# First attention block: values stationary in 32 columns, sums by a block of ones, result already turned

## The chip, the cores and the metric

The program runs on one core of a Trainium2 chip. The metric is device time in microseconds, the median over runs of the whole program. Engines are named as in the profile: PE is TensorE's matmul, PEld its weight load, DVE is VectorE, ACT is ScalarE, POOL is GpSimd, SP is SyncE (here it only issues DMAs, shown as SPq).

## The reference, cut to what matters

A tower of four layers over 64 images of 36 patches with 128 features: patch embedding, a first attention with relative positions, a gating attention, and a layer with attention and eight experts. The change touches the first attention alone. Its sequence is the 64 images, its batch the 36 patch positions, with 8 heads of 16 features:

```python
q_u, q_v = q + pos_bias_u, q + pos_bias_v
mat_ac = einsum('bhld,bhsd->bhls', q_u, k)
mat_bd = _rel_shift(einsum('bhld,xhnd->bhln', q_v, p))
attn = softmax((mat_ac + mat_bd) * hd ** -0.5, axis=-1)
out = einsum('bhls,bhsd->bhld', attn, v)
out = out.transpose(2, 0, 1, 3).reshape(L, B, E)
out = out @ out_proj_w.T + out_proj_b
```

The value vectors carry a bias of their own (the last third of `in_proj_b`, in the kernel the column `bv0`). Since a row of `attn` sums to one, that bias may be added after the weighted sum, or be sent through `out_proj_w` and added to `out_proj_b`.

## The kernel before

Three blocks run one after the other, with a barrier between them. `block0` does the embedding and the first attention, `block1` the next two attentions and the routing, `block2` the experts. Only `block0` is touched.

`block0` works on 18 tiles of 128 tokens; a tile is two patch positions of 64 images each. Every engine has its own order of stages, written out by hand. `pipeline(engine, stages, ...)` goes through 24 steps; in step c each stage works on tile c minus its lag. The first 8 steps are unrolled, steps 8 to 17 are a hardware loop whose body holds two steps (an even one and an odd one), and the rest is unrolled again. An engine goes strictly through its list, so a stage that waits holds up all that stand behind it. Buffers come in pairs, by the tile's parity.

PE's list is keys, queries, attend, embed, content, turn_x, positions, turn_o, turn_probs, values, project_out. ACT's is load_patches (a DMA), exponentials, copy_x, keep_positions, copy_o, copy_probs, copy_keys and two copies of the queries. DVE's is maxima, first_residual, reciprocals, divide, normalise2, values, embedded, second_residual, scores, normalise, bias_out. POOL computes inverse roots (root, root2) and the masked keys `kb`. SP's list is store (two DMAs of the finished tile `h2` to `hs_dram`), then shift_back: it waits for the position scores `bd`, sends them to `bd_dram`, waits until they have landed, and reads them back skewed into `bs` with two DMAs. That round trip is the relative shift. DVE's scores (L641) waits for `bs`.

The path of the attention result is this. The exponentials `ex` lie with queries in partitions; two heads at a time are turned by PE (L396) and copied by ACT to `pT` (L490), so that 128 partitions are two heads times 64 keys. `vv` holds the values of a tile copied for both halves of the partitions and masked with `half_mask`, so that a product with two heads in the contraction keeps them apart. It has 17 columns a head, the 17th being the mask itself, which gives the sum of the exponentials. `attend` (L410) loads `pT` as the stationary operand, 64 columns wide, and streams 34 columns of `vv`: 8 products. The result has queries in partitions. DVE inverts the 8 sums of a row (L621) and multiplies (L626) into `on`; PE turns `on` (`turn_o`, L438), ACT copies the turned result to `oT` and adds `bv0` (`copy_o`, L520), PE multiplies by `out_proj` (L455), DVE adds `out_b` (L652) into `att`.

Banks of PSUM are shared and handed on in a fixed cycle (`USERS`): the embedding and `out` share bank2, so embed waits until L652 has read the bank; `attend` and the turned exponentials share bank6; keys and queries, the turned `x` and the turned `o` share bank7.

Each fp32 matmul appears as two records of PE with two weight loads.

Of the kernel before, what the change touches and what calls it, by code (L numbers as in the profile page):

```python
# [28 lines left out]
P = 128  # L29
# [182 lines left out]
def block0(nc, ctx, sem, banks, bank01, W, col, row, w, w1, cols, bias_rows, patches, weights, weights1,  # L212
# [4 lines left out]
    def pair(name, shape, dt=F32):  # L217
# [16 lines left out]
    kS0 = pair("kS0", [P, P])  # L234
    kb = pair("kb", [P, HALF, P])
    in_half = sb("in_half", [P, HALF])
    vv = pair("vv", [P, 2, HEADS, HD + 1])
    pos_p = sb("pos_p", [P, REL])
    pb = sb("pb", [P, HALF, REL])
    bias_u = sb("bias_u", [P, 1])  # L240
# [4 lines left out]
    less = pair("less", [P, HEADS])  # L245
    ex = pair("ex", [P, HEADS * IMAGES])
    pT = pair("pT", [P, 4 * P])
    rs = pair("rs", [P, HEADS])
    on = pair("on", [P, HEADS, HD])
    oT = pair("oT", [P, P])  # L250
    st2 = pair("st2", [P, 6])
    mv2 = pair("mv2", [P, 2])
# [8 lines left out]
    patch_in = [sem("patch_in_even"), sem("patch_in_odd")]  # L261
    tok_in = sem("tok_in")
    half_pow_set = sem("half_pow_set")
    ones_set = sem("ones_set")
    half_mask_set = sem("half_mask_set")
    content_begun = sem("content_begun")
    biases_made = sem("biases_made")
# [26 lines left out]
    pT_copied = sem("pT_copied")  # L294
    pv_done = sem("pv_done")
    sums_inverted = sem("sums_inverted")
    attn_normal = sem("attn_normal")
    oT_done = sem("oT_done")
    oT_copied = sem("oT_copied")
    proj_done = sem("proj_done")  # L300
    att_biased = sem("att_biased")
    mv2_done = sem("mv2_done")
# [9 lines left out]
        "bank2": [("embed", 1, h_ready), ("out", 6, att_biased)],  # L312
        "bank3": [("v", 3, vv_made)],
        "bank01": [("content", 4, scores_added)],
        "bank6": [("attend", 6, attn_normal), ("probs", 5, pT_copied)],
        "bank7": [("kq", 3, qu_copied), ("x", 2, xT_copied), ("o", 6, oT_copied)],
        "bank45": [("positions", 3, bd_copied)],
    }
    AT = {user: bank for name, bank in (("bank2", banks[2]), ("bank3", banks[3]), ("bank6", banks[5][:, 0, :]), ("bank7", banks[5][:, 1, :]))
# [46 lines left out]
    def _(pe):  # L366
        pe.wait_ge(tok_in, 16)

        def embed(t):
            if isinstance(t.n, int) and t.n == 1:  # L370

                pe.wait_ge(weights_in, 48)
                nc.tensor.matmul(BD[:, 0, 0:REL], W("pos_w"), W("pos"), start=True, stop=True).then_inc(pos_projected, 1)
            pe.wait_ge(patch_in[t.par], 16 * (t.half + 1))
            bank_read(pe, "embed", t)
            for c in range(CHUNKS):
                mm = nc.tensor.matmul(AT["embed"][:, 0:P], patch[t.par][:, c * P:(c + 1) * P],  # L377
                                      W("tok", c * P, (c + 1) * P), start=(c == 0), stop=(c == CHUNKS - 1))
            mm.then_inc(tok_done, 1)
# [22 lines left out]
            nc.tensor.transpose(AT["x"][:, 0:P], xn[t.par][:, :], W("ident")).then_inc(xT_done, 1)  # L402

        def attend(t):
            done(pe, pT_copied, t)
            done(pe, vv_made, t)
            bank_read(pe, "attend", t)
            for s in range(2):
                for g in range(4):
                    mm = nc.tensor.matmul(  # L410
                        AT["attend"][s * IMAGES:(s + 1) * IMAGES, g * 34:(g + 1) * 34],
                        pT[t.par][:, g * P + s * IMAGES:g * P + (s + 1) * IMAGES],
                        vv[t.par][:, s, 2 * g:2 * g + 2, :].rearrange("p h d -> p (h d)"), start=True, stop=True)
            mm.then_inc(pv_done, 1)

        def queries(t):
# [15 lines left out]
                                      start=True, stop=True)  # L432
            mm.then_inc(v_done, 1)

        def turn_o(t):
            done(pe, attn_normal, t)
            bank_read(pe, "o", t)
            nc.tensor.transpose(AT["o"][:, 0:P], on[t.par][:, :, :].rearrange("p h d -> p (h d)"), W("ident"))\  # L438
              .then_inc(oT_done, 1)

        def positions(t):
            done(pe, qv_copied, t)
            if isinstance(t.n, int) and t.n == 0:
# [6 lines left out]
            mm.then_inc(bd_done, 1)  # L450

        def project_out(t):
            done(pe, oT_copied, t)
            bank_read(pe, "out", t)
            nc.tensor.matmul(AT["out"][:, 0:P], oT[t.par][:, :], W("out_proj"), start=True, stop=True)\  # L455
              .then_inc(proj_done, 1)

        pipeline(pe, [(keys, 3), (queries, 3), (attend, 6), (embed, 1), (content, 4),
                      (turn_x, 2), (positions, 3), (turn_o, 6), (turn_probs, 5), (values, 3),
                      (project_out, 6)], TILES, *LOOP)  # L460

    @block.scalar
    def _(act):
# [49 lines left out]
            reused(act, kb_made, t)  # L513
            nc.scalar.activation(kS0[t.par][:, :], AT["kq"][:, 0:P], ACT.Identity, bias=col("bk0")).then_inc(k_copied, 1)

        def copy_o(t):
            done(act, oT_done, t)
            reused(act, proj_done, t)

            nc.scalar.activation(oT[t.par][:, :], AT["o"][:, 0:P], ACT.Identity, bias=col("bv0")).then_inc(oT_copied, 1)  # L520

        pipeline(act, [(load_patches, 0), (copy_positions, 2), (exponentials, 5), (copy_x, 2), (keep_positions, 3),
                       (copy_o, 6), (copy_probs, 5), (copy_keys, 2), (queries(qv, bias_v, bd_done, qv_copied), 2),
                       (queries(qu, bias_u, ac_done, qu_copied), 2)], TILES, *LOOP)

    @block.gpsimd
    def _(pool):
        nc.gpsimd.memset(half_pow[:, :], -0.5).then_inc(half_pow_set, 1)
        nc.gpsimd.memset(eps[:, :], EPS).then_inc(half_pow_set, 1)
        for p in range(2):  # L530
            nc.gpsimd.memset(vv[p][:, :, :, :], 0.0).then_inc(ones_set, 1)
        pool.wait_ge(half_pow_set, 2)

        def root(t):
            pool.wait_ge(mv_done, t.n + 1)
            after(pool, xn_done, t.n - 1)
            nc.gpsimd.tensor_tensor(ve[t.par][:, :], mv[t.par][:, 1:2], eps[:, :], ALU.add).then_inc(ve_done, 1)
            pool.wait_ge(ve_done, t.n + 1)
            nc.gpsimd.tensor_tensor(rstd[t.par][:, :], ve[t.par][:, :], half_pow[:, :], ALU.pow).then_inc(rstd_done, 1)

        def root2(t):
            pool.wait_ge(mv2_done, t.n + 1)
            after(pool, nrm_done, t.n - 1)
            nc.gpsimd.tensor_tensor(ve2[t.par][:, :], mv2[t.par][:, 1:2], eps[:, :], ALU.add).then_inc(ve2_done, 1)
            pool.wait_ge(ve2_done, t.n + 1)
            nc.gpsimd.tensor_tensor(rstd2[t.par][:, :], ve2[t.par][:, :], half_pow[:, :], ALU.pow)\
              .then_inc(rstd2_done, 1)

        def keys(t):

            if isinstance(t.n, int) and t.n < W1_PARTS:

                part = slice(t.n * WIDTH_W1 // W1_PARTS, (t.n + 1) * WIDTH_W1 // W1_PARTS)
                pool.dma_start(w1[:, part], weights1[:, part]).then_inc(weights1_in, 16)
            if isinstance(t.n, int) and t.n == W1_PARTS:
# [12 lines left out]
        pipeline(pool, [(root, 0), (keys, 2), (root2, 5)], TILES, *LOOP)  # L568

    @block.vector  # L570
    def _(dve):
        dve.wait_ge(weights_in, 48)
        dve.wait_ge(ones_set, 2)
        for p in range(2):

            for s in range(2):
                nc.vector.tensor_copy(vv[p][:, s, :, HD:HD + 1].rearrange("p h o -> p (h o)"), W("half_mask"))\
                  .then_inc(ones_set, 1)
        nc.vector.tensor_tensor(in_half[:, :], W("head_mask", 0, HALF), W("head_mask", HALF, HEADS), ALU.add)\
          .then_inc(half_mask_set, 1)  # L580
        dve.wait_ge(half_mask_set, 1)
# [13 lines left out]
        def normalise(t):  # L595
# [3 lines left out]
                                    ALU.subtract, ALU.mult).then_inc(xn_done, 1)  # L599
            if isinstance(t.n, int) and t.n == 0:  # L600

                dve.wait_ge(pos_projected, 2)
                nc.vector.tensor_tensor(pb[:, :, :], over(pos_p[:, :], 1, HALF, [P, HALF, REL]),
                                        over(in_half[:, :], 2, REL, [P, HALF, REL]), ALU.mult).then_inc(pos_ready, 1)
# [9 lines left out]
            after(dve, stored[t.par], 32 * t.half)  # L614
            nc.vector.tensor_tensor(h2[t.par][:, :], h0[:, t.n, :], nrm[t.par][:, :], ALU.add).then_inc(h2_ready, 1)

        o = AT["attend"][:, 0:HEADS * (HD + 1)].rearrange("p (h d) -> p h d", h=HEADS)

        def reciprocals(t):
            done(dve, pv_done, t)  # L620
            nc.vector.reciprocal(rs[t.par][:, :], o[:, :, HD]).then_inc(sums_inverted, 1)  # L621

        def divide(t):
            done(dve, sums_inverted, t)
            reused(dve, oT_done, t)
            nc.vector.tensor_tensor(on[t.par][:, :, :], o[:, :, 0:HD], over(rs[t.par][:, :], 2, HD, [P, HEADS, HD]),  # L626
                                    ALU.mult).then_inc(attn_normal, 1)

        def values(t):
            done(dve, v_done, t)  # L630
# [1 line left out]
            shape = [P, 2, HEADS, HD]  # L632
            v = AT["v"][:, 0:2 * P].rearrange("p (s h d) -> p s h d", s=2, h=HEADS)
            mask = W("half_mask").unsqueeze(1).unsqueeze(3).broadcast_to(shape)
            nc.vector.tensor_tensor(vv[t.par][:, :, :, 0:HD], v, mask, ALU.mult).then_inc(vv_made, 1)

        def scores(t):
            dve.wait_ge(bd_back[t.par], 32 * (t.half + 1))
# [10 lines left out]

        def bias_out(t):  # L650
            done(dve, proj_done, t)
            nc.vector.tensor_tensor(att[t.par][:, :], AT["out"][:, 0:P], row("out_b"), ALU.add).then_inc(att_biased, 1)  # L652

        def first_residual(t):
            done(dve, att_biased, t)
# [895 lines left out]
```

## Time and profile before

| what | value |
|---|---|
| median of 3 runs | 502.32 us (501.13 to 502.49) |
| the profiled execution | 505.72 us, its span 503.9 us |
| PE busy | 396.4 us, 79% |
| PEld busy | 317.1 us, 63% |
| ACT busy | 306.4 us, 61% |
| DVE busy | 281.3 us, 56% |
| POOL busy | 194.5 us, 39% |
| mean granted clock of TensorE | 0.864 |
| last instruction of `block0` on DVE | starts at 156.43 us |

The shares are means over the whole span. `block0` takes roughly the first 157 us of it. The profiled execution is 3.4 us above the median of the timed runs, and 1.8 us of it lie outside the span.

### The profile page before, as it was taken

How to read it: one execution, taken by the hardware profiler on the slowest of the kernel's cores; microseconds unless marked ns; L12 is line 12 of the kernel's file. 1: busy time of each engine (PE TensorE's matmuls, PEld its weight loads, DVE VectorE, ACT ScalarE, POOL GpSimd, SP SyncE). 2: the span in 40 equal slices, each digit the busy share in tenths (PEclk: the TensorE clock that was granted, in tenths of full speed). 3: DMA queues.
4: the chain of work that ended last, by engine and by line, in shares of the span. 5: the costliest groups of instructions: out<-in, count | busy, mean ns of one | idle time of the engine just before them, and what ended most of it. 6: DMA issues, size and time to landing. Idle time of an engine off the chain costs nothing. (4 is left out here: it accounts for less than half of the span.)

```text
span 503.9 us, 12093 instructions
## 1 busy us (share of the span) xinstructions
PE 396.4 (79%) x2998; PEld 317.1 (63%) x2999; DVE 281.3 (56%) x1008; ACT 306.4 (61%) x1016; POOL 194.5 (39%) x378
## 2 busy tenths in 40 slices
PE   4788999999851688999999999999998300199991
PEld 3546667666540466778788788777867200099991
DVE  2345566666563345687877877878664430035551
ACT  1456757767740244789888888888876200067770
POOL 1424523333211232345444454454432047424452
PEclk9979989999965555799999999999999555589997
DMA  5667565654421980000000000000000012233330
GB/s 179 200 173 217 152 191 178 177 185 139 119 77 33 356 358 6 5 8 18 10 16 13 9 18 9 13 13 9 18 11 23 9 44 89 72 75 94 94 90 27
DMA packets 45777, 44.45 MB, mean 88 GB/s; under 512 B 22904, under 2 KB 39116, under 8 KB 45424
## 3 DMA queue, kind: packets, MB, share of 16 engines
q1 hardware_dynamic: 40448, 31.33, 21.2%
q10 hardware_dynamic: 2592, 7.08, 4.4%
q0 software_dynamic: 2704, 5.65, 3.8%
q8 instruction: 14, 0.23, 0.2%
q14 instruction: 19, 0.16, 0.1%
HBM read 27.05 MB, written 17.90 MB: 89 GB/s over the span
## 5 line engine op out<-in xcount | busy, mean ns | idle before, releaser
L483 ACT ACTIVATE ex<-s,less 128x64 f32<-128x64 f32 x144 | 36.3, 337 | 16.5 <-DVE less L647 15.6
L977 ACT ACTIVATE ex<-bank,less 108x108 f32<-108x108 f32 x176 | 44.5, 361 | 0.4 <-DVE less L1186 0.4
L809 POOL TENSOR_TENSOR rstd<-ve,pow_col 108x1 f32<-108x1 f32 x66 | 39.2, 594 | 5.2
L806 POOL TENSOR_TENSOR ve<-mv,eps_ 108x1 f32<-108x1 f32 x66 | 13.1, 199 | 66.8 <-DVE mv L1067 66.8
L1282 POOL DMA_INDIRECT out<-res,to x25 | 24.1, 962 | 38.4 <-DVE res L1459 26.3
L377 PE MATMUL bank<-w,patch 128*128 128x128 f32 x216 | 31.2, 299 | 9.4 <-DMA patch<-patches 6.3
L912 PE MATMUL bank<-v,pT 108*108 108x68 f32 x352 | 37.4, 259 | 0.7 <-ACT pT L1002 0.7
L1370 ACT ACTIVATE hT<-bank,first_w 128x128 f32<-128x128 f32 x100 | 28.6, 369 | 14.2 <-PE bank L1331 8.1
L912 PEld LDWEIGHTS bank<-v,pT 108*108 108x108 f32 x352 | 35.1, 175 | 1.4 <-ACT pT L1002 0.9
L1363 ACT ACTIVATE t2T<-bank,cols 128x128 f32<-128x128 f32 x25 | 11.7, 468 | 38.3 <-PE bank L1324 38.2
L1324 PE MATMUL bank<-w,nt 128*128 128x128 f32 x25 | 7.4, 295 | 35.0 <-DMA nt<-sorted_dram 34.9
L827 POOL TENSOR_TENSOR kb<-kS,in_half 128x432 f32<-128x432 f32 x22 | 20.0, 907 | 38.0 <-ACT kS L996 38.0
L377 PEld LDWEIGHTS bank<-w,patch 128*128 128x128 f32 x216 | 27.9, 207 | 10.1 <-DMA w<-weights 5.4
L641 DVE TENSOR_TENSOR s<-bank,bs 128x512 f32<-128x512 f32 x18 | 12.5, 692 | 36.8 <-DMA bs<-bd_dram 36.8
L1443 DVE COPY first_w<-W_sb 128x516 f32 x25 | 10.9, 435 | 35.7 <-ACT hT L1370 33.6
L1331 PE MATMUL bank<-t2T,first_w 128*128 128x128 f32 x200 | 29.2, 292 | 0.0
L1275 POOL DMA_INDIRECT sorted_dram<-sent,slot x22 | 21.6, 982 | 19.6 <-issue 19.6
L986 ACT ACTIVATE relu<-bank,cols 128x108 f32<-128x108 f32 x44 | 15.5, 352 | 22.3 <-PE bank L851 22.2
L1346 PE MATMUL bank<-W_sb,hT 128*128 x200 | 28.1, 285 | 0.4 <-ACT hT L1370 0.4
L1088 DVE SCALAR_TENSOR_TENSOR mixb<-gate,mix 128x108 f32<-128x108 f32 x44 | 12.9, 293 | 25.6 <-POOL mix L817 19.0
L1331 PEld LDWEIGHTS bank<-t2T,first_w 128*128 128x128 f32 x200 | 26.0, 203 | 1.8 <-issue 1.4
L1324 PEld LDWEIGHTS bank<-w,nt 128*128 128x128 f32 x25 | 3.8, 153 | 35.3 <-issue 35.0
(204 smaller groups left out, 1201.8 us busy)
## 6 DMA issues: line engine op xcount, KB each, us to landing
bd_dram<-bd SPq DMA_DIRECT2D x18, 508.0 KB, 2.8
patch<-patches ACTq DMA_DIRECT2D x18, 384.0 KB, 3.2
bs<-bd_dram SPq DMA_DIRECT2D x36, 128.0 KB, 3.2
sorted_dram<-empty SPq DMA_DIRECT2D x1, 3225.0 KB, 16.2
W_sb<-W SPq DMA_DIRECT2D x1, 2064.0 KB, 18.0
W_sb<-W SPq DMA_DIRECT2D x1, 2048.0 KB, 22.0
rest<-sorted_dram SPq DMA_DIRECT2D x25, 65.0 KB
nt<-sorted_dram SPq DMA_DIRECT2D x25, 64.0 KB
```

Source lines behind the costliest of these rows:

```text
L377: mm = nc.tensor.matmul(AT["embed"][:, 0:P], patch[t.par][:, c * P:(c + 1) * P], W("tok", c * P, (c + 1) * P), start=(c == 0), stop=(c == ...
L483: e = nc.scalar.activation(ex[t.par][:, h * IMAGES:(h + 1) * IMAGES], s1[t.par][:, h, :], ACT.Exp, bias=less[t.par][:, h:h + 1])
L809: nc.gpsimd.tensor_tensor(rstd[t.par][:, :], ve[t.par][:, :], pow_col[0:G, :], ALU.pow)\
L827: nc.gpsimd.tensor_tensor(kb[t.par][:, :, :], over(kS[t.par][:, :], 1, HALF, [P, HALF, G]), over(in_half1[:, :], 2, G, [P, HALF, G]), ALU. ...
L912: mm = nc.tensor.matmul(T[0:G, b, at:at + FOUR], pT[t.par][:, h, :], v17[t.par][:, b * HALF:(b + 1) * HALF, :].rearrange("p h d -> p (h d) ...
L977: e = nc.scalar.activation(ex[t.par][:, h, :], S[0:G, h // HALF, (h % HALF) * G:(h % HALF + 1) * G], ACT.Exp, bias=less[t.par][:, h:h + 1])
L986: nc.scalar.activation(relu[t.par][:, :], at[:, 0:G], ACT.Relu, bias=col(f"tb{k}"))
L1275: pool.indirect_dma_start(out=sorted_dram, out_offset=bass.IndirectOffsetOnAxis(ap=slot[0:rows, g:g + 1], axis=0), in_=sent[0:rows, g, :], ...
L1282: pool.indirect_dma_start(out=out, out_offset=bass.IndirectOffsetOnAxis(ap=to[t.par][:, 0:1], axis=0), in_=res[t.par][:, :], in_offset=Non ...
L1331: mm = nc.tensor.matmul(HT[t.par][:, c * P:(c + 1) * P], first_w[t.par][:, c * P:(c + 1) * P], tT[t.par][:, :], start=True, stop=True)
L1346: mm = nc.tensor.matmul(YB[t.par][:, 0:P], hT[t.par][:, c * P:(c + 1) * P], W2_sb[:, bass.ds(e * FF + c * P, P)], start=(c == 0), stop=(c ...
L1370: g = nc.scalar.activation(hT[t.par][:, c * P:(c + 1) * P], HT[t.par][:, c * P:(c + 1) * P], ACT.Gelu_apprx_tanh, bias=first_w[t.par][:, F ...
```

## The change

`attend` exchanges its operands. `vv` is now the stationary operand, two heads of 16 values in 32 columns, and `pT` is streamed, 64 columns at a time. The four pairs of heads write to four groups of 32 partitions. The result therefore has features in partitions, as `out_proj` wants them. Four more products, with a stationary block of 32 columns (`half_ones`, ones for the head that a column belongs to) stream 128 columns of `pT` and leave the sum of each head in all its 16 partitions, so the sums stand in a tile of 128x128 beside the result. DVE inverts that tile and multiplies directly into `oT`. `turn_o` and `copy_o` are gone, and with them the 17th column of `vv`. The value bias is sent through `out_proj` once, near the start, and joins `out_b` in `out_bias`.

```diff
-    vv = pair("vv", [P, 2, HEADS, HD + 1])
+    vv = pair("vv", [P, 2, HEADS, HD])
+    half_ones = sb("half_ones", [P, 2, HD])
+    bvb0 = sb("bvb0", [P, P])
+    out_bias = sb("out_bias", [P, P])
-    rs = pair("rs", [P, HEADS])
-    on = pair("on", [P, HEADS, HD])
+    rs = pair("rs", [P, P])
...
-        "bank6": [("attend", 6, attn_normal), ("probs", 5, pT_copied)],
-        "bank7": [("kq", 3, qu_copied), ("x", 2, xT_copied), ("o", 6, oT_copied)],
+        "bank6": [("attend", 6, oT_made), ("probs", 5, pT_copied)],
+        "bank7": [("kq", 3, qu_copied), ("x", 2, xT_copied)],
...  (PE, embed of tile 1, behind the matmul of L373)
+                pe.wait_ge(bv_spread0, 1)
+                nc.tensor.matmul(BD[:, 1, 0:P], bvb0[:, :], W("out_proj"), start=True, stop=True).then_inc(bias_moved, 1)
...  (PE, attend)
             for s in range(2):
                 for g in range(4):
-                    mm = nc.tensor.matmul(
-                        AT["attend"][s * IMAGES:(s + 1) * IMAGES, g * 34:(g + 1) * 34],
-                        pT[t.par][:, g * P + s * IMAGES:g * P + (s + 1) * IMAGES],
-                        vv[t.par][:, s, 2 * g:2 * g + 2, :].rearrange("p h d -> p (h d)"), start=True, stop=True)
+                    nc.tensor.matmul(AT["attend"][2 * g * HD:2 * (g + 1) * HD, s * IMAGES:(s + 1) * IMAGES],
+                                     vv[t.par][:, s, 2 * g:2 * g + 2, :].rearrange("p h d -> p (h d)"),
+                                     pT[t.par][:, g * P + s * IMAGES:g * P + (s + 1) * IMAGES], start=True, stop=True)
+            for g in range(4):
+                mm = nc.tensor.matmul(AT["attend"][2 * g * HD:2 * (g + 1) * HD, P:2 * P],
+                                      half_ones[:, :, :].rearrange("p h d -> p (h d)"), pT[t.par][:, g * P:(g + 1) * P],
+                                      start=True, stop=True)
             mm.then_inc(pv_done, 1)
-        def turn_o(t):            (PE: removed, with its place in the list)
-        def copy_o(t):            (ACT: removed, with its place in the list)
...  (PE, project_out)
-            done(pe, oT_copied, t)
+            done(pe, oT_made, t)
...  (POOL, start: two memsets of vv removed; DVE, start:)
-            for s in range(2):
-                nc.vector.tensor_copy(vv[p][:, s, :, HD:HD + 1].rearrange("p h o -> p (h o)"), W("half_mask"))\
-                  .then_inc(ones_set, 1)
+        nc.vector.tensor_copy(bvb0[:, :], col("bv0").broadcast_to([P, P])).then_inc(bv_spread0, 1)
+        nc.vector.tensor_copy(half_ones[:, :, :], over(W("half_mask", 0, 2), 2, HD, [P, 2, HD])).then_inc(half_ones_set, 1)
...  (DVE, normalise of tile 0, ahead of pb)
+                dve.wait_ge(bias_moved, 1)
+                nc.vector.tensor_tensor(out_bias[:, :], BD[:, 1, 0:P], row("out_b"), ALU.add).then_inc(bias_made, 1)
+                dve.wait_ge(bias_made, 1)
...  (DVE, reciprocals and divide)
-            nc.vector.reciprocal(rs[t.par][:, :], o[:, :, HD]).then_inc(sums_inverted, 1)
+            nc.vector.reciprocal(rs[t.par][:, :], AT["attend"][:, P:2 * P]).then_inc(sums_inverted, 1)
-            nc.vector.tensor_tensor(on[t.par][:, :, :], o[:, :, 0:HD], over(rs[t.par][:, :], 2, HD, [P, HEADS, HD]),
-                                    ALU.mult).then_inc(attn_normal, 1)
+            nc.vector.tensor_tensor(oT[t.par][:, :], AT["attend"][:, 0:P], rs[t.par][:, :], ALU.mult).then_inc(oT_made, 1)
...  (DVE, bias_out)
-            nc.vector.tensor_tensor(att[t.par][:, :], AT["out"][:, 0:P], row("out_b"), ALU.add).then_inc(att_biased, 1)
+            nc.vector.tensor_tensor(att[t.par][:, :], AT["out"][:, 0:P], out_bias[:, :], ALU.add).then_inc(att_biased, 1)
```

## Rows read from the trace of the kernel before

**Rows 1.** Seven steps of the loop (window, busy time and records by engine, clock, DMA).

```profile
71.90:120.10 48.20, 45.38 (x395) 32.70 (x393) 31.77 (x107) 34.88 (x106) 17.45 (x35) 1.00 0.59 177
```

**Rows 2.** Who waited for whom, 40 to 130 us: total, times, longest.

```profile
PE bank L455 <- ACT oT L520: 4.0, 12, 0.4
...
PE bank L377 <- DVE att L652: 2.6, 2, 1.3
```

**Rows 3.** PE in order of time: start, length, instructions merged by line.

```profile
63.92 2.90 PE L377 MATMUL bank<-w,patch 128*128 128x128 f32 x12 [1.26 <-DVE att L652]
...
102.91 0.33 PE L438 MATMUL bank<-w,on 128*128 128x128 f32 x1
103.07 0.60 PE L396 MATMUL bank<-w,ex 128*128 128x128 f32 x4
...
104.51 0.48 PE L455 MATMUL bank<-w,oT 128*128 128x128 f32 x2 [0.39 <-ACT oT L520]
...
105.73 0.91 PE L410 MATMUL bank<-vv,pT 128*64 128x34 f32 x16
106.57 1.60 PE L377 MATMUL bank<-w,patch 128*128 128x128 f32 x12
...
108.11 0.66 PE L388 MATMUL bank<-kb,qu 64*64 64x256 f32 x8
108.70 0.33 PE L402 MATMUL bank<-w,xn 128*128 128x128 f32 x1
```

**Rows 4.** ACT in order of time: the copy that L455 waits for.

```profile
104.02 0.36 ACT L520 ACTIVATE oT<-bank,cols 128x128 f32<-128x128 f32 x1
```

**Rows 5.** SP's DMA queue in order of time: start and length of issuing.

```profile
103.25 1.25 SPq L360 DMA_DIRECT2D hs_dram<-h  x2
104.61 0.52 SPq L347 DMA_DIRECT2D bd_dram<-bd  x1
107.44 1.31 SPq L354 DMA_DIRECT2D bs<-bd_dram  x2
109.68 1.26 SPq L360 DMA_DIRECT2D hs_dram<-h  x2
111.25 0.33 SPq L347 DMA_DIRECT2D bd_dram<-bd  x1
```

**Rows 6.** DVE in order of time over the same steps.

```profile
100.20 0.21 DVE L621 RECIPROCAL rs<-bank 128x8 f32<-128x8 f32 x1
100.44 0.29 DVE L626 TENSOR_TENSOR on<-bank,rs 128x128 f32<-128x128 f32 x1
101.30 0.34 DVE L609 TENSOR_SCALAR nrm<-h,mv,rstd 128x128 f32 x1 [0.56 <-POOL rstd L546]
...
102.77 0.29 DVE L615 TENSOR_TENSOR h<-h,nrm 128x128 f32<-128x128 f32 x1
...
105.03 0.29 DVE L652 TENSOR_TENSOR att<-bank,bias_rows 128x128 f32<-128x128 f32 x1 [0.15 <-PE bank L455]
...
111.11 0.69 DVE L641 TENSOR_TENSOR s<-bank,bs 128x512 f32<-128x512 f32 x1 [1.62 <-DMA bs<-bd_dram]
...
116.45 0.29 DVE L615 TENSOR_TENSOR h<-h,nrm 128x128 f32<-128x128 f32 x1
```

**Rows 7.** Reciprocals of DVE by shape, whole span: busy us, mean ns of one.

```profile
L1165 DVE RECIPROCAL grec<-gsum 108x1 f32<-108x1 f32 x22 | 3.6, 164 | 0.8
L621 DVE RECIPROCAL rs<-bank 128x8 f32<-128x8 f32 x18 | 3.5, 194 | 1.5 <-PE bank L410 1.5
...
L1403 DVE RECIPROCAL sent<-esum 108x22 f32<-108x22 f32 x1 | 0.3, 293 | 0.0
```

**Rows 8.** The last tile, all engines in order of time.

```profile
149.98 1.49 PE L410 MATMUL bank<-vv,pT 128*64 128x34 f32 x16 [0.35 <-ACT pT L490]
...
151.51 0.21 DVE L621 RECIPROCAL rs<-bank 128x8 f32<-128x8 f32 x1 [0.60 <-PE bank L410]
...
153.04 0.80 PE L455 MATMUL bank<-w,oT 128*128 128x128 f32 x2 [0.46 <-ACT oT L520]
```

More of the change, by code:

```diff
@@ L263, in block0 @@
     half_pow_set = sem("half_pow_set")
-    ones_set = sem("ones_set")
+    half_ones_set = sem("half_ones_set")
+    bv_spread0 = sem("bv_spread0")
+    bias_moved = sem("bias_moved")
+    bias_made = sem("bias_made")
     half_mask_set = sem("half_mask_set")
@@ L296, in block0 @@
     sums_inverted = sem("sums_inverted")
-    attn_normal = sem("attn_normal")
-    oT_done = sem("oT_done")
-    oT_copied = sem("oT_copied")
+    oT_made = sem("oT_made0")
     proj_done = sem("proj_done")
@@ L407, in attend @@
             bank_read(pe, "attend", t)
+            if isinstance(t.n, int) and t.n == 0:
+                pe.wait_ge(half_ones_set, 1)
             for s in range(2):
                 for g in range(4):
-                    mm = nc.tensor.matmul(
-                        AT["attend"][s * IMAGES:(s + 1) * IMAGES, g * 34:(g + 1) * 34],
-                        pT[t.par][:, g * P + s * IMAGES:g * P + (s + 1) * IMAGES],
-                        vv[t.par][:, s, 2 * g:2 * g + 2, :].rearrange("p h d -> p (h d)"), start=True, stop=True)
+                    nc.tensor.matmul(AT["attend"][2 * g * HD:2 * (g + 1) * HD, s * IMAGES:(s + 1) * IMAGES],
[5 more added lines that the diff above has]
+                                      start=True, stop=True)
             mm.then_inc(pv_done, 1)
@@ L433, in values @@
             mm.then_inc(v_done, 1)
[L435 to L439, printed above, removed]
         def positions(t):
@@ L458, in _ @@
         pipeline(pe, [(keys, 3), (queries, 3), (attend, 6), (embed, 1), (content, 4),
-                      (turn_x, 2), (positions, 3), (turn_o, 6), (turn_probs, 5), (values, 3),
+                      (turn_x, 2), (positions, 3), (turn_probs, 5), (values, 3),
                       (project_out, 6)], TILES, *LOOP)
@@ L514, in copy_keys @@
             nc.scalar.activation(kS0[t.par][:, :], AT["kq"][:, 0:P], ACT.Identity, bias=col("bk0")).then_inc(k_copied, 1)
[L516 to L520, printed above, removed]
         pipeline(act, [(load_patches, 0), (copy_positions, 2), (exponentials, 5), (copy_x, 2), (keep_positions, 3),
-                       (copy_o, 6), (copy_probs, 5), (copy_keys, 2), (queries(qv, bias_v, bd_done, qv_copied), 2),
+                       (copy_probs, 5), (copy_keys, 2), (queries(qv, bias_v, bd_done, qv_copied), 2),
                        (queries(qu, bias_u, ac_done, qu_copied), 2)], TILES, *LOOP)
@@ L529, in _ @@
         nc.gpsimd.memset(eps[:, :], EPS).then_inc(half_pow_set, 1)
-        for p in range(2):
-            nc.gpsimd.memset(vv[p][:, :, :, :], 0.0).then_inc(ones_set, 1)
         pool.wait_ge(half_pow_set, 2)
@@ L572, in _ @@
         dve.wait_ge(weights_in, 48)
-        dve.wait_ge(ones_set, 2)
-        for p in range(2):
-            for s in range(2):
-                nc.vector.tensor_copy(vv[p][:, s, :, HD:HD + 1].rearrange("p h o -> p (h o)"), W("half_mask"))\
-                  .then_inc(ones_set, 1)
+        nc.vector.tensor_copy(bvb0[:, :], col("bv0").broadcast_to([P, P])).then_inc(bv_spread0, 1)
+        nc.vector.tensor_copy(half_ones[:, :, :], over(W("half_mask", 0, 2), 2, HD, [P, 2, HD])).then_inc(half_ones_set, 1)
         nc.vector.tensor_tensor(in_half[:, :], W("head_mask", 0, HALF), W("head_mask", HALF, HEADS), ALU.add)\
@@ L615, in second_residual @@
             nc.vector.tensor_tensor(h2[t.par][:, :], h0[:, t.n, :], nrm[t.par][:, :], ALU.add).then_inc(h2_ready, 1)
-        o = AT["attend"][:, 0:HEADS * (HD + 1)].rearrange("p (h d) -> p h d", h=HEADS)
         def reciprocals(t):
             done(dve, pv_done, t)
-            nc.vector.reciprocal(rs[t.par][:, :], o[:, :, HD]).then_inc(sums_inverted, 1)
+            nc.vector.reciprocal(rs[t.par][:, :], AT["attend"][:, P:2 * P]).then_inc(sums_inverted, 1)
         def divide(t):
             done(dve, sums_inverted, t)
-            reused(dve, oT_done, t)
-            nc.vector.tensor_tensor(on[t.par][:, :, :], o[:, :, 0:HD], over(rs[t.par][:, :], 2, HD, [P, HEADS, HD]),
-                                    ALU.mult).then_inc(attn_normal, 1)
+            reused(dve, proj_done, t)
+            nc.vector.tensor_tensor(oT[t.par][:, :], AT["attend"][:, 0:P], rs[t.par][:, :], ALU.mult).then_inc(oT_made, 1)
         def values(t):
@@ L634, in values @@
             mask = W("half_mask").unsqueeze(1).unsqueeze(3).broadcast_to(shape)
-            nc.vector.tensor_tensor(vv[t.par][:, :, :, 0:HD], v, mask, ALU.mult).then_inc(vv_made, 1)
+            nc.vector.tensor_tensor(vv[t.par][:, :, :, :], v, mask, ALU.mult).then_inc(vv_made, 1)
         def scores(t):
```

## Prediction

> **What bounds the kernel now.** I read the busy times of stretches first, then the list of waits, then the timelines of PE, SP, DVE and ACT over the same four steps. The reader is to see that two things run at one pace in this block.
>
> One is PE. From the embedding at 71.90 to the one seven steps later PE is busy 45.38 of 48.20 us, a step of 6.89 us, at the full granted clock [rows 1]. It waits about a third of a microsecond in each step, ahead of `project_out`, for ACT's copy of `oT`: 4.0 us in 12 waits [rows 2], 0.39 in the step shown [rows 3], the copy having begun at 104.02 [rows 4]. By this view alone PE is the bound, and all that leaves PE is gained.
>
> The other is a ring that PE's busy share does not show. Take a tile pair's even member: DVE starts `h2` (L615) at 102.77; SP issues its store at 103.25, which takes it 1.25; only then can SP issue `bd` to memory, at 104.61; it waits for it to land and issues the way back at 107.44 [rows 5]; DVE, idle 1.62 us until then, starts `scores` at 111.11 and reaches its next even `h2` at 116.45 [rows 6]. That is 13.68 us around, and two of PE's steps are 13.77. Nothing in it waits for PE or ACT by any listed wait. So SP, the round trip and DVE's own list fill two steps already. In the odd steps the ring has some air: the store is issued at 109.68 and done 1.26 later, at 110.94, but `bd` goes out at 111.25, 0.2 later than right behind it [rows 5], because ACT has it ready no sooner; and L652 waits 0.15 for PE [rows 6].
>
> **The change part by part.**
>
> *Attend on PE.* Now 16 records take 0.84 us from their start to the embedding's, 52 ns each, for 64 columns loaded and 34 streamed [rows 3]. After, 16 records load 32 and stream 64, 96 columns for 98: the same 52 ns. The 8 records of sums load 32 and stream 128. The embedding's 12 records (128 loaded, 128 streamed) take 1.54 us, 128 ns each [rows 3]; between 98 columns at 52 and 256 at 128, 160 columns come to 82 ns. Going one after another: 0.84 + 8 x 0.082 = 1.50 us. The lower bound comes from `content`, whose neighbouring products use disjoint parts of the array: 320 columns a record would be 159 ns on that line, and 8 records take 0.59 us, 74 each [rows 3], a ratio of 0.47. With that ratio attend takes 0.70. I take 1.15 between the two, since content's records are long and these short: +0.3 us a step, ends -0.14 and +0.66.
>
> The Trainium skill, TensorEngine Tiling (Array Packing), section Theoretical Speedup, lets a dimension of at most 32 go up to four times as fast; by that attend would be 1.50 / 4 = 0.38, an estimate from the page's factor, and PE's step half a microsecond shorter than mine. The same page, section Instruction Overhead, says that a product with few streamed columns has a floor of about 60 cycles and speaks against that factor here. No row of this trace has 32-column tiles.
>
> *Turn_o and the wait.* `turn_o` holds PE from 102.91 to 103.07, 0.16 us [rows 3]. `project_out` waits now for DVE's divide, which ends long before, so its 0.31 to 0.39 of waiting goes [rows 2, 3]. PE's step: 6.89 - 0.16 - 0.35 + 0.3 = 6.68 us, ends 6.24 and 7.04.
>
> *ACT.* It loses 0.36 us a step [rows 4]. The copy of `bd`, which is what SP wants, stands ahead of it in ACT's list and gains nothing from that; `pT` comes 0.25 earlier and waits for PE anyway. Worth nothing, covered by ACT's idle time.
>
> *The reciprocal on DVE.* From 8 elements a partition it becomes 128. The rows have 1, 8 and 22 elements: 164, 194 and 293 ns [rows 7]. From 1 to 22 the slope is 6.1 ns an element, from 8 to 22 it is 7.1. At 128 that gives 0.94 and 1.04 us. I take 0.98, five times what it was. The next lines follow 0.24 and then about 0.2 behind (reciprocal at 100.20, divide at 100.44) [rows 6], so normalise2 could start at 100.20 + 0.98 + 0.03 + 0.21 = 101.42, where it starts at 101.30 today after 0.56 us of waiting for POOL's root. The wait hides all but 0.12 us (0.08 to 0.18). Without that cover it would be 0.78. Queued behind it are values, embedded and second_residual, so `h2` and SP's store are 0.12 later, on the ring. The even ring becomes 13.68 + 0.12 = 13.80: a step of 6.9, what it is.
>
> The Trainium skill, VectorE: DVE Perf Modes, says that the reciprocal runs by an iterated divide with a repeat count of 8. The slope of the rows is below that if the count means eight cycles an element. At that reading it would be 8.3 ns an element, an estimate from the page's count and about 1.2 us for the instruction.
>
> *The start.* DVE's four small copies become two, at the same cost. PE has one more product (two records, about 0.3 us, as L455) while it waits for tile 0's sum. DVE gets an addition of 128x128 (0.29, as L626 [rows 6]) and a wait on itself ahead of `pb`. That puts normalise of tile 1 up to 0.4 later. The turn of `x` and the positions of tile 0 stand behind it on PE, and the first round trip behind those: +0.4 (0 to 0.5).
>
> *The end.* For the last tile everything is in series: attend at 149.98 takes 1.49 at the lower clock level, reciprocal at 151.51, project_out at 153.04 [rows 8]. After: attend +0.4 (ends -0.2, +1.0, twice the loop's values less what is hidden by the pipeline), reciprocal +0.78, and the turn and the copy go: project_out followed divide's start (0.24 behind the reciprocal) by 1.29 and will follow it by about 0.35, -0.94. Sum +0.25.
>
> **The sum**, in the last tile's path: start +0.4; the first attend stands ahead of a position product on PE before the ring rules, +0.3; seven turns of the ring at +0.12, +0.8; the odd steps' air of 0.2 + 0.15 is used up, seven turns of which the first few count until the odd `scores` meets DVE's even work, -1.3; the end +0.25. Together +0.45 us. The profiled execution of 505.72 (span 503.9) would become 506.2, and the median, 3.4 below it, 502.8. The stall moves: PE no longer waits at L455 but ahead of the embedding, for L652 to free bank2, about 0.2 us a step.
>
> **The rivals.**
>
> *PE is the bound and the ring gives way* (0.21). For it: PE is busy 94% of the window [rows 1], and the ring's landings differ, 2.7 to 2.8 out in the rows, so a change of phase against the patch loads could shorten it. Against it: no slack in the even turn. It gives 0.21 a step over 14 steps, -2.9, with start and end +0.65: 500.1. With attend at 0.70 and a ring that follows, 494.
>
> *The products do not run side by side, and PE becomes slower* (0.12). If attend costs over 0.84 + 0.16 + 0.35 = 1.35 us, PE's step is above today's. At 1.50 it is 7.04, 0.15 a step over 14, +2.1, and the end +1.0 for its +0.4: 505.7. For it: the records are short. Against it: content's overlap.
>
> *The reciprocal is dearer* (0.09). At 1.2 us, 0.22 more in each of seven turns and at the end, +1.8: 504.6. Against it: the slopes of rows 7. It is the page's reading above.
>
> *PE's clock falls* (0.09). PE waited for L652 twice, 2.6 us in all [rows 2], and after one of these waits the embedding took 2.90 us where 1.60 is usual (at 63.92 and 106.57) [rows 3]. With 0.2 us more of idle time at that place, the other wait may end the same way: 1.3 us for each, two of them +2.6: 505.4.
>
> *My forecast* (0.49): the ring keeps the pace.
>
> **How the numbers follow.** About 0.3%, 1.5 us, is what a measurement of this kernel can tell from no change. The forecast lies within it, but landings of `bd` and `bs` that change by 0.2 would add or take 1.4 over seven turns, so I leave some of it to both signs. Faster is the first rival: 0.21. Slower are the other three, 0.30. Same is the rest, 0.49. The forecast's own range is 501.0 to 504.4. The whole range goes to the rivals' times and half the landing term beyond: 499.4 to 506.2.
>
> **What would show it.** The loop's step in the changed profile: 6.9 if the ring rules, 6.7 or less if PE does. The reciprocal of 128x128 near 0.98 us. Attend's 24 records between 0.70 and 1.50 us. The wait at L455 gone and one ahead of the embedding in its place. SP sending `bd` right behind the store in odd steps too. If instead SP waits for ACT's `bd` in all steps, PE was the bound and I am wrong on the ring; if the loop's step is over 7.0 with PE never waiting, attend is what I undervalued.

## The result, and the profile after

| | median | runs | lowest to highest |
|---|---|---|---|
| before | 503.06 us | 10 | 501.13 to 507.83 |
| after | 511.57 us | 10 | 505.47 to 516.01 |

The ratio is 1.0117 (95% interval 1.0069 to 1.0165): 1.2% slower, some 6 us. It is smaller than that of the two medians, because it leaves out runs that lie far above the fastest of their kernel. I had forecast 502.8 and a range up to 506.2. The changed kernel also scatters more: over 10 us from run to run, where before has 7.

The page of the profiled execution, its span and first busy times:

```profile
span 510.8 us, 12290 instructions
...
PE 385.3 (75%) x3126; PEld 304.7 (60%) x3127; DVE 293.2 (57%) x1007; ACT 302.8 (59%) x998; POOL 193.8 (38%) x376
```

PE has 11 us less work, ACT 4 us less, DVE 12 us more. DVE's last `h2` of this block starts at 167.54, where it started at 156.43: the block is 11.1 us longer. The later blocks are untouched, and in this profile 4 us shorter; over the profiles of this study, from the first load of the second block to the end of the span, they take 338 to 347 us. So this block is compared by stages, and whole kernels by their ratios.

What PE did, in order of time (start, length, instructions merged by line), to be held against [rows 3]:

```profile
67.36 0.43 PE L418 MATMUL bank<-pT,vv 128*32 128x64 f32 x16
67.58 0.43 PE L422 MATMUL bank<-pT,half_ones 128*32 128x128 f32 x8
67.94 1.60 PE L382 MATMUL bank<-w,patch 128*128 128x128 f32 x12
...
73.22 0.43 PE L418 MATMUL bank<-pT,vv 128*32 128x64 f32 x16
...
86.70 0.43 PE L418 MATMUL bank<-pT,vv 128*32 128x64 f32 x16
...
91.08 2.45 PE L382 MATMUL bank<-w,patch 128*128 128x128 f32 x12 [3.73 <-DVE att L645]
```

The new attend takes 0.58 us from its start to the embedding's, in place of 0.84. Between the attends of 67.36 and 73.22, with no wait in it, a step of PE is 5.86 us, a whole microsecond less than the 6.89 of [rows 1]. Then PE stands 3.73 us ahead of an embedding.

Who waited for whom, 40 to 130 us (total, times, longest), to be held against [rows 2]:

```profile
DVE s L634 <- DMA bs<-bd_dram: 26.9, 11, 6.6
...
PE bank L382 <- DVE att L645: 19.3, 8, 6.1
```

The wait for ACT's copy of `oT` is gone, and one ahead of the embedding has come in its place, as predicted. But it is 19.3 us where I had 0.2 a step. What PE waits for is L645, which stands behind `scores` on DVE, and `scores` waits for `bs`, up to 6.6 us. SP's queue over four steps, to be held against [rows 5], and ACT's queue with the patch load:

```profile
66.75 0.33 SPq L350 DMA_DIRECT2D bd_dram<-bd  x1
69.44 1.31 SPq L357 DMA_DIRECT2D bs<-bd_dram  x2
...
72.94 0.52 SPq L350 DMA_DIRECT2D bd_dram<-bd  x1
76.28 1.31 SPq L357 DMA_DIRECT2D bs<-bd_dram  x2
...
80.08 0.52 SPq L350 DMA_DIRECT2D bd_dram<-bd  x1
84.93 1.31 SPq L357 DMA_DIRECT2D bs<-bd_dram  x2
...
88.17 0.52 SPq L350 DMA_DIRECT2D bd_dram<-bd  x1
92.55 1.31 SPq L357 DMA_DIRECT2D bs<-bd_dram  x2
```

```profile
67.94 0.34 ACTq L471 DMA_DIRECT2D patch<-patches  x1
...
73.51 0.34 ACTq L471 DMA_DIRECT2D patch<-patches  x1
...
80.22 0.34 ACTq L471 DMA_DIRECT2D patch<-patches  x1
...
86.99 0.37 ACTq L471 DMA_DIRECT2D patch<-patches  x1
```

Read the two together. Against the issue of `bd`, the patch load comes at +1.19, +0.57, +0.14 and -1.18 us, and `bd` needs 2.7, 3.3, 4.9 and 4.4 us until the way back is issued. In the kernel before `bd` went at 104.61 and the load at 106.45, +1.84, and it needed 2.83 [rows 5]. PE creeps ahead step by step, the load with it, until it lands on `bd`; the long round trip then stops PE, the distance is reset, and the same four steps begin again (the issues of `bd` at 97.24, 103.42, 110.70 and 118.54 in the changed kernel have the distances +1.17, +0.57, +0.14 and -1.56).

In the long trips the DMA engines do not carry less, they have two transfers to carry. Windows from the issue of `bd` to that of the way back, of the kernel before (columns as in [rows 1]; the last two are the DMA engines' busy share and GB/s):

```profile
104.61:107.44 2.83, 2.73 (x29) 2.38 (x30) 2.27 (x8) 1.60 (x6) 0.65 (x3) 1.00 0.52 198
```

and of the changed kernel:

```profile
66.75:69.44 2.69, 2.62 (x41) 2.16 (x40) 2.40 (x6) 2.31 (x8) 0.62 (x2) 1.00 0.69 232
80.08:84.93 4.85, 3.73 (x34) 2.14 (x27) 4.44 (x13) 2.77 (x11) 0.94 (x3) 1.00 0.63 197
88.17:92.55 4.38, 1.47 (x9) 1.50 (x10) 2.62 (x8) 0.90 (x4) 0.04 (x1) 0.89 0.72 229
```

The rate lies between 197 and 232 GB/s and is not tied to the length of the trip. The short windows carry 560 and 624 KB, little more than the 508 KB of `bd`; the long ones carry 955 and 1003 KB, enough for `bd` and the 384 KB of patches. The Trainium skill, Trainium Kernel Development and Optimization, section Key Constraints, says that DMAs issued from the queues of SP, ACT and POOL run on the same 16 engines and interleave; the trace agrees.

### The profile page after: what moved, and what is told of

It is laid out like the page before. It is cut to its first block and busy times, and to the rows that moved or that the text cites. A ratio compares the mean times of both kernels' runs of the same rounds, so it can differ in the third digit from the quotient of the medians.

```text
span 510.8 us, 12290 instructions
## 1 busy us (share of the span) xinstructions
PE 385.3 (75%) x3126; PEld 304.7 (60%) x3127; DVE 293.2 (57%) x1007; ACT 302.8 (59%) x998; POOL 193.8 (38%) x376
## 5 line engine op out<-in xcount | busy, mean ns | idle before, releaser
L382 PE MATMUL bank<-w,patch 128*128 128x128 f32 x216 | 33.1, 311 | 26.1 <-DVE att L645 19.3
L382 PEld LDWEIGHTS bank<-w,patch 128*128 128x128 f32 x216 | 29.7, 218 | 29.0 <-issue 17.8
L1268 POOL DMA_INDIRECT sorted_dram<-sent,slot x22 | 21.6, 982 | 19.3 <-issue 19.3
L541 POOL TENSOR_TENSOR ve<-mv,eps 128x1 f32<-128x1 f32 x18 | 3.4, 191 | 65.0 <-DVE mv L654 65.0
```

The costliest lines, as they stand in the source:

```text
L1268: pool.indirect_dma_start(out=sorted_dram, out_offset=bass.IndirectOffsetOnAxis(ap=slot[0:rows, g:g + 1], axis=0), in_=sent[0:rows, g, :], ...
```

## The experiments

Each was timed in rounds with the kernel before on the same chip; the ratio is to that. Theory A: the change lets PE run ahead, ACT's patch load follows PE, and falls onto the round trip of `bd`, which holds DVE and then PE. Theory B: the reciprocal of 128 columns lengthens DVE's part. Theory C: the clock.

**The load later, in the changed kernel.**

```diff
-        pipeline(act, [(load_patches, 0), (copy_positions, 2), (exponentials, 5), (copy_x, 2), ...
+        pipeline(act, [(copy_positions, 2), (exponentials, 5), (load_patches, 0), (copy_x, 2), ...
```

> The changed kernel with the patch load issued behind the exponentials in ACT's list instead of ahead of them, about 2 us later in a step. Theory A (the patch load, now early against the copy of bd to memory, stretches SP's round trip): bd lands in about 2.8 us again instead of 4.2 in the median, the stalls of 4 to 6 us ahead of the embedding go, and the time falls by 6 us or more below the changed kernel, to 498 to 504. Theory B (the longer reciprocal on DVE lengthens the ring by itself): no change, 508 to 512. Theory C (the clock that falls in the waits): only the stalls matter, as in A, but with bd's landing unchanged.

Measured: 498.96 us, ratio 0.9947 (0.9919 to 0.9975). One move of a DMA takes 1.7% off the changed kernel and puts it below the kernel before. `bd` and the load in the DMA list, 40 to 130 us (count, size, median us from issue to landing), of the changed kernel:

```profile
bd_dram<-bd SPq DMA_DIRECT2D x11, 508.0 KB, 4.2
patch<-patches ACTq DMA_DIRECT2D x11, 384.0 KB, 4.3
```

and with the late load:

```profile
bd_dram<-bd SPq DMA_DIRECT2D x13, 508.0 KB, 2.8
patch<-patches ACTq DMA_DIRECT2D x10, 384.0 KB, 3.2
```

PE in the same kernel, three embeddings in a row:

```profile
67.53 1.57 PE L382 MATMUL bank<-w,patch 128*128 128x128 f32 x12 [0.99 <-DVE att L645]
74.38 1.60 PE L382 MATMUL bank<-w,patch 128*128 128x128 f32 x12 [0.94 <-DVE att L645]
81.30 1.57 PE L382 MATMUL bank<-w,patch 128*128 128x128 f32 x12 [0.99 <-DVE att L645]
```

From 59 us on the patch load comes 2.0 to 2.5 us behind `bd`. That is a step of 6.9 us with PE waiting a microsecond in each: the picture of the prediction, in which the ring of store, round trip and DVE keeps the pace. SP sends `bd` right behind the store in every step there. C falls as the cause, since `bd`'s landing has moved.

**The load earlier, in the kernel before.**

```diff
-        pipeline(act, [(load_patches, 0), (copy_positions, 2), ...
-                       (copy_o, 6), (copy_probs, 5), (copy_keys, 2), ...
+        act.dma_start(patch[0][:, :], patches[0]).then_inc(patch_in[0], 16)
+        pipeline(act, [(copy_positions, 2), ...
+                       (copy_o, 6), (copy_probs, 5), (load_patches, -1), (copy_keys, 2), ...
```

> The kernel before with the patch load issued ahead of the copy of the keys in ACT's list, 1 to 1.5 us earlier in a step (ACT's loop ends one turn earlier and the last two steps are written out, to keep the index in range). Theory A: bd's landing rises towards 4 us and the kernel gets slower by 3 to 9 us, 505 to 512. Theory B: no change beyond 1 us.

Measured: 517.41 us, ratio 1.0274 (1.0227 to 1.0322), above what I expected. The loss can be given to the kernel before without any part of the change. SP's queue and ACT's, of the profiled execution (524.5 us, above this kernel's median):

```profile
78.62 0.33 SPq L347 DMA_DIRECT2D bd_dram<-bd  x1
83.46 1.31 SPq L354 DMA_DIRECT2D bs<-bd_dram  x2
```

```profile
78.32 0.34 ACTq L466 DMA_DIRECT2D patch<-patches  x1
```

The load goes out 0.3 us ahead of `bd`, and `bd` needs 4.8 us.

**The reciprocal out of the changed kernel.**

```diff
-            nc.vector.reciprocal(rs[t.par][:, :], AT["attend"][:, P:2 * P]).then_inc(sums_inverted, 1)
+            nc.vector.tensor_copy(rs[t.par][:, :], AT["attend"][:, P:2 * P]).then_inc(sums_inverted, 1)
```

> The changed kernel with the reciprocal of the sums replaced by a copy of the same shape, so the result of the attention is multiplied by the sums and not divided. It shortens DVE's instruction from 0.94 to about 0.29 us. Theory B: the ring loses what the reciprocal cost it and the time falls to that of the kernel before or below, 500 to 503. Theory A: the reciprocal is mostly hidden behind the wait for POOL's root; the time falls by 1 to 2 us at the end of the block and in the ring, 508 to 510, with the same stalls.

Measured: 507.52 us, ratio 1.0110 (1.0064 to 1.0156). The interval is nearly that of the change itself. This kernel leaves out the division, multiplying by the sums instead. A shorter instruction on DVE does not bring the time back, and `bd` still lands in 4.2 us in the median. B falls as the main cause.

**The long reciprocal into the kernel before.**

```diff
-            nc.vector.reciprocal(rs[t.par][:, :], o[:, :, HD]).then_inc(sums_inverted, 1)
+            nc.vector.reciprocal(rs[t.par][:, :, :], o[:, :, :]).then_inc(sums_inverted, 1)
...  (rs is made larger, and the divide reads its 17th column)
```

> The kernel before with the reciprocal taken of all 136 columns of the attention result instead of the 8 sums; nothing else changes and the result is the same. Theory B: the ring lengthens by most of the added 0.75 us a step, over 505 and up to 512. Theory A and the prediction: 0.1 to 0.2 us in each turn of the ring and 0.8 at the end, 503.5 to 505.5, with bd landing in 2.8 us as before.

Measured: 503.68 us, ratio 1.0050 (1.0024 to 1.0076), 2.5 us by the ratio, inside the prediction's band. `bd` lands in 3.2 us there in the median, not 2.8: from 69.61 on every second patch load follows `bd` by only 0.55 us, and that round trip needs 3.40 us where the others need 2.82. How the 2.5 us divide between this and the longer instruction is not shown.

**The load later, in the kernel before** (the same edit as the first).

> The kernel before with the patch load issued behind the exponentials in ACT's list. It tells what the change is worth where the patch load is out of the way in both. Theory A: the kernel before had its load in a good phase already, so little is left to gain: 499.5 to 502.5, and the change with the late load stays 0.5 to 2 us below it. Rival (a late load is good for any of them by more than that, and the change itself is worth nothing or less): 498 or below.

Measured: 498.17 us, ratio 0.9943 (0.9918 to 0.9969). I had expected 499.5 at the least and the changed twin below it. The kernel before didn't have its load at a good distance throughout either: at 54.31 and 62.06 the load followed `bd` by 0.74 and 0.43 us and the trips took 4.12 and 3.50; in this run the trips at 53.31 and 61.08, with the load 2.92 and 2.12 behind, took 3.63 and 2.84. And with the load out of the way in both, 0.9943 and 0.9947, the change is worth nothing that these runs can tell.

**More work for PE, in the changed kernel.**

```diff
-            for s in range(2):
+            for s in (0, 1, 0, 1):
                 twice = xT[t.par][:, s, :, :].rearrange("p r l -> p (r l)")
```

> The changed kernel with the two products of values issued twice, 0.45 to 0.6 us of PE work more in each step, placed ahead of project_out and so ahead of the keys whose end sends ACT to the patch load; the results are the same. Theory A (it is PE's haste that brings the patch load onto the copy of bd): the load comes about 0.5 us later against bd, fewer round trips are stretched, and the kernel gets faster by the added work: 503 to 510. Rival (PE's time is what counts, or the phase has nothing to do with it): the same or slower, 511 to 519.

Measured: 507.26 us, ratio 1.0080 (1.0045 to 1.0115). It isn't slower than the changed kernel for its half microsecond of added work a step, but the intervals overlap, so that it is faster is not shown. The trace leans to A: from 55 us on the load stands 0.3 to 0.6 us behind `bd` in every step and never ahead of it, `bd` lands in 3.7 us in the median instead of 4.2, and no wait ahead of the embedding between 50 and 120 us is longer than 1.74 us.

**The load cut to a sixth, at its early place.** From tile 2 on only the first 128 of a partition's 768 values are loaded; the embedding works on what lies in the buffer.

```diff
-            act.dma_start(patch[t.par][:, :], patches[t.n]).then_inc(patch_in[t.par], 16)
+            width = CHUNKS * P if isinstance(t.n, int) and t.n < 2 else P
+            act.dma_start(patch[t.par][:, 0:width], patches[t.n][:, 0:width]).then_inc(patch_in[t.par], 16)
```

> The changed kernel with the patch load left at its early place but cut to a sixth of its bytes from tile 2 on (64 KB; the other chunks keep what tile 0 or 1 left there, so the embedding of later tiles is of mixed patches). Theory A in its narrow form (it is the bytes of the load that go ahead of or beside bd, not the order of the issues): bd lands in 2.6 to 2.9 us, no wait of 3 us or more ahead of the embedding, and the time is at or below that of the late load, 492 to 499. If the place of the issue matters by itself, the landings stay near 4 and the time over 505.

Measured: 500.20 us, ratio 0.9958 (0.9933 to 0.9982).

> The same cut in the kernel before, as the measure for the one above. If the change is worth about nothing where the round trip isn't disturbed and the ring of store, round trip and DVE holds both, the two come out within 2 us of each other, 493 to 500. If the two differ by 3 us or more with the changed one faster, PE's time counts there too.

Measured: 498.97 us, ratio 0.9911 (0.9889 to 0.9934). The DMA list of the changed kernel, 40 to 130 us:

```profile
bd_dram<-bd SPq DMA_DIRECT2D x12, 508.0 KB, 3.0
patch<-patches ACTq DMA_DIRECT2D x10, 64.0 KB, 2.2
```

`bd` lands in 3.0 us and the time falls by 1.6%, with the load issued where it was: at a distance of +0.14 us a round trip needs 3.3 us, where it needed 4.85 with the whole load. It is the bytes. The kernel before gains 0.9% by the same cut, and the twins lie 1.2 us apart by their medians, within the 2 us expected, the changed one being the slower: here too the change is worth nothing. But the changed one came out above its band of 492 to 499, two waits of 2.0 and 2.9 us remain (at 53.92 and 62.68), and one landing, of the `bd` sent at 51.67, takes 5.9 us. Its cause is open. POOL issues fetches for the second block at 50.75 and 51.88, but no run takes them away.

**The store behind the round trip in SP's list**, on top of the late load, in both kernels.

```diff
-        pipeline(sp, [(store, 7), (shift_back, 3)], TILES, *LOOP)
+        pipeline(sp, [(shift_back, 3), (store, 7)], TILES, *LOOP)
```

> The changed kernel with the late patch load, and with store behind shift_back in SP's list, so that bd is sent as soon as ACT has copied it and DVE's h2 is off the ring. If the ring of DVE, SP and the round trip is what holds the step at 6.9 us, the step falls to PE's own 6.2 to 6.5 and the kernel to 489 to 496. If PE, or DVE for another reason, holds the step, nothing changes: 498 to 500.

Measured: 493.85 us, ratio 0.9844 (0.9806 to 0.9883).

> The kernel before with the late patch load and store behind shift_back. By the prediction's reading both PE and the ring run at 6.9 us a step there, so taking the ring away alone changes little: 499 to 502. If the ring alone held it, it falls with its changed twin, below 497.

Measured: 497.22 us, ratio 0.9897 (0.9860 to 0.9934). The kernel before came out below the 499 to 502 that I expected, but not clearly: against its late load alone it gains no more than its interval. It keeps 6.9 us a step of PE; the changed one gains 1%, with a step of 6.75 that still has a wait of 0.5 to 1.2 us ahead of the embedding.

**And `bias_out` ahead of `scores` in DVE's list**, on top of both, in both kernels.

```diff
-                       (embedded, 0), (second_residual, 6), (scores, 3), (normalise, 0),
-                       (bias_out, 5)], TILES, *LOOP)
+                       (embedded, 0), (second_residual, 6), (bias_out, 5), (scores, 3),
+                       (normalise, 0)], TILES, *LOOP)
```

> The changed kernel with late load and store behind shift_back, and with bias_out ahead of scores in DVE's list, so that bank2 comes free for the embedding before bs has landed. In its twin without this, PE waits 0.5 to 1.2 us ahead of each embedding for L645, which stands behind scores. If that wait is what holds the step at 6.75 us, the step falls to 6.2 or so and the kernel to 484 to 491. If bs itself or DVE's work holds it, the wait only moves to content or the exponentials and nothing changes: 492 to 496.

Measured: 488.94 us, ratio 0.9722 (0.9699 to 0.9745). It beats both kernels.

> The same two moves and the same order of DVE in the kernel before. There PE is busy all of its 6.87 us a step and waits only for ACT's copy of oT, so nothing is to be gained: 495 to 498.5, and the difference to the changed twin is what the change is worth once PE is the bound, 4 to 9 us.

Measured: 494.51 us, ratio 0.9844 (0.9814 to 0.9874), a little below the band. PE in the changed one, embeddings seven steps apart (the five between left out), and who waited, 50 to 120 us:

```profile
64.84 1.60 PE L382 MATMUL bank<-w,patch 128*128 128x128 f32 x12
71.52 1.60 PE L382 MATMUL bank<-w,patch 128*128 128x128 f32 x12 [0.20 <-DMA patch<-patches]
...
109.13 1.60 PE L382 MATMUL bank<-w,patch 128*128 128x128 f32 x12
```

```profile
PEld bank L401 <- ACT ex L488: 12.9, 11, 1.9
DVE s L634 <- DMA bs<-bd_dram: 7.6, 10, 1.2
```

The step is 44.29 / 7 = 6.33 us; in the kernel before with the same moves it is 6.90 (65.85 to 114.14). The embedding has no wait for DVE left, and what is late next is the exponentials on ACT. Between the twins lie 0.9722 and 0.9844, 1.2% or 6 us: what the change is worth in this kernel once the round trip is no longer in its way.

## Why the prediction was wrong

*What bounds the kernel: right, and confirmed.* The two paces were there. With the load out of the way the changed kernel steps at 6.9 us with SP sending `bd` right behind the store, and opening the ring in two places let the step fall to 6.33.

*The step that failed* is the round trip, which I took as a constant of the ring, with 0.2 us of play per landing. By play I mean that I let a landing change by 0.2 us at most. I had written that the copy on ACT was worth nothing and that the stall would move to the place ahead of the embedding. The stall did move there, and that is where I should have gone on: PE then runs everything behind the embedding earlier against DVE, the keys too; ACT's copies of the keys and queries wait for those; and the patch load stands right behind them in ACT's list. The load's distance to `bd` was +1.84 us in the rows; a gain of 1 us a step on PE uses that up in two steps. Of a step that is moved, its DMAs count, and this one was moved by nobody's edit. I named the phase against the patch loads, that is, their distance in time to `bd`, only as something that might shorten the ring. Its price, read from the changed trace, is up to 2 us for a landing of `bd`, more where the way back is hit as well (84.93 to 89.79, 4.9 us to `scores`, where [rows 5] and [rows 6] have 3.7): from the embedding at 34.36 to the twelfth after it the changed kernel needs 94.90 us, the kernel before 85.97 for the same twelve steps, 8.9 of the block's 11.1 us. Of these 8.9, 3.8 fall into the first four steps, where POOL's fetches of weights are under way in both kernels; the rest falls into the eight steps of the pattern shown.

*Attend.* I took 1.15 us between 0.70 and 1.50. It took 0.58, below my lower end. Content's overlap of two was the wrong pattern. The 16 records of the products take 0.22 us where the serial count gives 0.84, 3.8 times, so more than two of the four column groups work at once; the 8 of the sums take 0.36 for 0.66, 1.8 times. Together 1.50 over 0.58 is 2.6. The Trainium skill, TensorEngine Tiling (Array Packing), section Theoretical Speedup, allows up to four; the trace lies between that and my lower end. By that factor PE's step would have been 0.8 us shorter than mine (1.15 less 0.38), not half a microsecond as the prediction says. The floor of about 60 cycles that I had cited against the factor does not show: 14 ns a record are 34 cycles at 2.4 GHz.

PE's step without waits was 5.86 us, where my lower end was 6.24. Attend explains 0.12 of that. The other term is the wait ahead of `project_out`, which I sized at 0.35 a step. From the turn of `x` (L431, now L442) to attend, the kernel before:

```profile
103.51 0.61 PE L431 MATMUL bank<-w,xT 128*128 128x128 f32 x4
...
110.61 0.61 PE L431 MATMUL bank<-w,xT 128*128 128x128 f32 x4
...
112.40 0.91 PE L410 MATMUL bank<-vv,pT 128*64 128x34 f32 x16
```

and the changed one:

```profile
71.87 0.61 PE L442 MATMUL bank<-w,xT 128*128 128x128 f32 x4
```

That is 2.22 us (to the 105.73 of [rows 3]) and 1.79 before, and 1.35 after (to 73.22): 0.65 a step in the mean, since PE also lost time around the wait that the list of waits does not count. Both errors made PE faster and the collision worse.

*Turn_o and its wait:* gone, as said.

*The reciprocal.* Predicted 0.98 us, measured 0.94:

```profile
L615 DVE RECIPROCAL rs<-bank 128x128 f32<-128x128 f32 x18 | 16.9, 938 | 1.2 <-PE bank L422 1.2
```

The slope of 6.1 ns an element in [rows 7] held. The reading of eight cycles an element (the Trainium skill, VectorE: DVE Perf Modes, section First, the fixed hardware budget, names a repeat count of 8), 1.2 us, did not. It was hidden behind POOL's root, as said. DVE of the changed kernel, and of the kernel before:

```profile
73.10 0.69 DVE L634 TENSOR_TENSOR s<-bank,bs 128x512 f32<-128x512 f32 x1 [1.72 <-DMA bs<-bd_dram]
...
78.24 0.29 DVE L611 TENSOR_TENSOR h<-h,nrm 128x128 f32<-128x128 f32 x1
```

```profile
97.72 0.69 DVE L641 TENSOR_TENSOR s<-bank,bs 128x512 f32<-128x512 f32 x1 [2.02 <-DMA bs<-bd_dram]
```

From `scores` to the next `h2` DVE needs 5.14 us, and 5.07 a step later (80.22 to 85.29); before it needed 5.05 (97.72 to the 102.77 of [rows 6]) and 5.34 (111.11 to 116.45). The 0.12 that I had added is not to be told from that scatter.

*The start:* `pb` and tile 0's positions are 0.1 late (14.50 for 14.39), not 0.4. *The end:* for the last tile

```profile
161.67 0.66 PE L418 MATMUL bank<-pT,vv 128*32 128x64 f32 x16 [0.35 <-ACT pT L495]
162.07 0.69 PE L422 MATMUL bank<-pT,half_ones 128*32 128x128 f32 x8
162.81 0.96 DVE L615 RECIPROCAL rs<-bank 128x128 f32<-128x128 f32 x1 [0.21 <-PE bank L422]
163.80 0.29 DVE L620 TENSOR_TENSOR oT<-bank,rs 128x128 f32<-128x128 f32 x1
164.15 0.80 PE L460 MATMUL bank<-w,oT 128*128 128x128 f32 x2 [1.40 <-DVE oT L620]
```

attend to `project_out` is 2.48 us against 3.06 in [rows 8]: a gain of 0.6, where I had a loss of 0.25, again by attend.

*The rivals.* "PE is the bound" describes the kernel once the ring is opened, not this one. The clock did fall after long waits: the granted clock was 0.50 over the embedding at 60.28 and 0.60 over the one at 91.08, where a level of 0.50 is 1.2 GHz and 1.00 is 2.4, and they took 2.90 and 2.45 us. That came as a consequence: where the waits are short, with the late load, the loop's embeddings take 1.6. With the one at 121.88 (2.52 us) the three are 3.1 us longer than usual, where the kernel before had one such, 1.3 us longer [rows 3]; what part of the loss this makes is not separated. The rival "PE becomes slower" asked for an attend above 1.35 us, and its sum of 505.7 comes to 505.5 by its own figures. None of my rivals was the one that came.

## What to carry to other kernels

When an engine is going to get faster, list the DMAs that are issued behind its results, on whatever queue, and read their distance to the transfers that others wait for; if the engine gains more than that distance, the two can fall together. Whether a transfer hides is a matter of its distance to the others: here one move of a load in ACT's list was worth 1.7%, more than the products, the turn and the copy that the change saved. And a saving that vanishes in a ring of several engines may be worth keeping: it gave nothing with the ring closed and 6 us with it open.

## What the runs showed of the hardware that I had not expected

With 32 stationary columns in four column groups, 16 fp32 records of 64 columns start within 0.22 us (67.36 to 67.58), 14 ns each, and the 8 of 128 columns within 0.36, 45 ns each. A record of 128 by 128 in the embedding takes 128 ns [rows 3].

DVE's reciprocal takes 164, 194, 293, 938 and 988 ns for 1, 8, 22, 128 and 136 elements a partition. From 22 to 128 and from 128 to 136 that is 6.1 and 6.3 ns an element; only the short one of 8 lies some 10 ns below the line.

The round trip's first half, 508 KB, rises from 2.7 to 4.9 us according to whether a 384 KB transfer of another queue is issued 1.2 us behind it or with it, with 197 to 232 GB/s moved in all. Past 60 us, where POOL's fetches are over, the distances of several kernels line up: 2.8 us at +1.6 and 3.4 at +0.55 (the long reciprocal in the kernel before), 3.7 to 3.8 at +0.3 (more work for PE), 4.8 at -0.3 (the load earlier). Near the start of the block it isn't the distance alone: at 38.73 the kernel before needs 4.24 us with the load at +1.43.
